# Attention scores of a head pair on two 64-row tiles of TensorE's array, in place of 96 stacked rows with zero keys

### What does this kernel compute?

```python
q = _apply_rope((x @ wq.T + bq).reshape(B, S, H, D).transpose(0, 2, 1, 3), cos, sin)
k = _apply_rope((x @ wk.T + bk).reshape(B, S, KV, D).transpose(0, 2, 1, 3), cos, sin)
scores = jnp.einsum('bhqd,bhkd->bhqk', q, jnp.repeat(k, G, axis=1))
scores = jnp.where(causal[None, None, :, :], -jnp.inf, scores)
attn = jax.nn.softmax(scores / sqrt(D), axis=-1)
out = jnp.einsum('bhqk,bhkd->bhqd', attn, v)
```

### Which lines change?

Head 0 of a pair moves to rows 0 to 47 and head 1 to rows 64 to 111, in `qs` and in `ks`; only `ks[:, 0]` is used, and it holds the keys twice, once for each half. A score product reads 48 rows (49 with the row of maxima) in place of 96 (98). The zero fills of `ks` go. The mask of a diagonal unit is added by four products of 64 rows, two for each head, in place of one product of 128 rows per bank; a narrow unit no longer has both heads in one bank. In the main loop the two score products of a pair are issued one behind the other, and the weighted sum and the units, which stood behind each block, stand behind the pair. `max_rows` stands ahead of the pair whose bank it uses.

```diff
-PAIR = 2 * STACK
-SHIFT = PAIR
-ROWS = PAIR + 2
+HALF_ROWS = P // 2
+SHIFT = STACK
+ROWS = STACK + 1
...
-    return {"ident": sb("ident", [P, P]), "identb": sb("identb", [P, P], BF16), "future": sb("future", [P, P], BF16),
+    return {"ident": sb("ident", [P, P]), "identb": sb("identb", [P, 2 * P], BF16), "future": sb("future", [P, 2 * P], BF16),
...
-        sp.dma_start(f32(kept["ks"][STACK * half:STACK * half + STACK, half, :, c * CW:c * CW + CW]),
+        sp.dma_start(f32(kept["ks"][HALF_ROWS * half:HALF_ROWS * half + STACK, 0, :, c * CW:c * CW + CW]),
...
-    sp.dma_start(f32(kept["qs"][STACK * half:STACK * half + STACK, pairs, c * CW:c * CW + CW]),
+    sp.dma_start(f32(kept["qs"][HALF_ROWS * half:HALF_ROWS * half + STACK, pairs, c * CW:c * CW + CW]),
...
-            sp.wait_ge(k_zero, 3)
             sp.wait_ge(shift_copied, 16)
-            sp.dma_start(f32(ks[SHIFT:SHIFT + 2, :, :, :]), scratch["shift"]).then_inc(kept["shift_in"], 16)
+            for half in range(2):
+                row = HALF_ROWS * half + SHIFT
+                sp.dma_start(f32(ks[row:row + 1, 0, :, :]), scratch["shift"]).then_inc(kept["shift_in"], 16)
...
+            def mask_tables():
+
+                nc.gpsimd.memset(identb[:, :], 0.0).then_inc(tables, 1)
+                nc.gpsimd.memset(future[:, :], 0.0).then_inc(tables, 1)
+                pool.wait_ge(tables, 2)
+                nc.gpsimd.affine_select(out=identb[:, :], in_=identb[:, :], compare_op=ALU.not_equal, fill=1.0,
+                                        base=HALF_ROWS, pattern=[[-1, 2 * P]], channel_multiplier=1).then_inc(tables, 1)
+                nc.gpsimd.affine_select(out=future[:, :], in_=future[:, :], compare_op=ALU.is_ge, fill=MASKED,
+                                        base=HALF_ROWS, pattern=[[-1, 2 * P]], channel_multiplier=1).then_inc(tables, 1)
...
-            nc.gpsimd.memset(f32(ks[:, 0, :, :]), 0.0).then_inc(k_zero, 1)
...
-            nc.vector.memset(f32(ks[:, 1, 0:KV - 1, :]), 0.0).then_inc(k_zero, 1)
-            nc.vector.memset(f32(ks[:, 1, KV - 1, :]), 0.0).then_inc(k_zero, 1)
...
 def unit_scores(ps, bank, u):
 
-    width = u[3]
-    if 2 * width <= CW:
-        return ps[:, bank, 0:2 * width].rearrange("p (h k) -> p h k", h=2)
-    return ps[:, bank:bank + 2, 0:width]
+    return ps[:, bank:bank + 2, 0:u[3]]
+
+
+def score_rows(i, rows):
+
+    return slice(HALF_ROWS * (i % 2), HALF_ROWS * (i % 2) + rows)
 
 
 def unit_products(nc, kept, scores, n, u):
@@ -563,17 +570,17 @@
     qs, ks, identb, future = (kept[m] for m in ("qs", "ks", "identb", "future"))
     g, (qt, pair, k0, width) = ITEMS[n][0], u
     diagonal = k0 + width == (qt + 1) * P
-    one_bank = diagonal and 2 * width <= CW
     for half in range(2):
-        mm_ = nc.tensor.matmul(scores[:, half, :], qs[0:PAIR, 2 * g + pair, qt * P:qt * P + P],
-                               ks[0:PAIR, half, g, k0:k0 + width],
-                               start=not (one_bank and half), stop=not diagonal)
-        if diagonal and not one_bank:
-            mm_ = nc.tensor.matmul(scores[:, half, width - P:width], identb[:, :], future[:, :],
-                                   start=False, stop=True)
-    if one_bank:
-        mm_ = nc.tensor.matmul(scores[:, :, width - P:width], identb[:, :],
-                               future[:, None, :].to_broadcast([P, 2, P]), start=False, stop=True)
+        rows = score_rows(half, STACK)
+        mm_ = nc.tensor.matmul(scores[:, half, :], qs[rows, 2 * g + pair, qt * P:qt * P + P],
+                               ks[rows, 0, g, k0:k0 + width], start=True, stop=not diagonal)
+    if diagonal:
+        for part in range(2):
+            for half in range(2):
+
+                rows, at = slice(HALF_ROWS * half, HALF_ROWS * half + HALF_ROWS), HALF_ROWS * (1 + half - part)
+                mm_ = nc.tensor.matmul(scores[:, half, width - P:width], identb[rows, at:at + P], future[rows, at:at + P],
+                                       start=False, stop=bool(part))
     return mm_
...
-    return G * (groups_before(n) + rows_tile(n)) + G - 1
+    return G * (groups_before(n) + rows_tile(n)) + G // 2
...
-                    sp.dma_start(f32(qs[SHIFT + half:SHIFT + half + 1, 2 * g:2 * g + 2, c * CW:c * CW + CW]),
+                    row = HALF_ROWS * half + SHIFT
+                    sp.dma_start(f32(qs[row:row + 1, 2 * g:2 * g + 2, c * CW:c * CW + CW]),
...
-                    for i in range(G):
-                        u = G * k + i
-                        if (u == rows_block(n) and n + 1 < NI) or u == 0:
-                            pe.wait_ge(mt_done, n + (2 if u else 1))
-                            if u == 0:
-
-                                pe.wait_ge(unit_done, FIRST_ROWS_UNIT + 2)
-                        elif u >= len(BANKS_S):
-                            pe.wait_ge(exp_done, u - len(BANKS_S) + 1)
-                        nc.tensor.matmul(ps[:, score_bank(u), off:CW], ks[0:ROWS, i % 2, g, kt * P:kt * P + P],
-                                         qs[0:ROWS, 2 * g + i // 2, c * CW + off:c * CW + CW],
-                                         start=True, stop=True).then_inc(score_ready, 1)
-                        if u + 1 == rows_block(n) and n + 1 < NI:
+                    for first in range(0, G, 2):
+                        if G * k + first == rows_block(n) and n + 1 < NI:
                             max_rows(n + 1)
-                        if i == 2 and k >= LAG:
+                        for i in (first, first + 1):
+                            u = G * k + i
+                            if (u == rows_block(n) and n + 1 < NI) or u == 0:
+                                pe.wait_ge(mt_done, n + (2 if u else 1))
+                                if u == 0:
+
+                                    pe.wait_ge(unit_done, FIRST_ROWS_UNIT + 2)
+                            elif u >= len(BANKS_S):
+                                pe.wait_ge(exp_done, u - len(BANKS_S) + 1)
+                            rows = score_rows(i, ROWS)
+                            nc.tensor.matmul(ps[:, score_bank(u), off:CW], ks[rows, 0, g, kt * P:kt * P + P],
+                                             qs[rows, 2 * g + i // 2, c * CW + off:c * CW + CW],
+                                             start=True, stop=True).then_inc(score_ready, 1)
+                        if first and k >= LAG:
                             weigh(k - LAG)
-                        for m, unit in PLACED.get((n, j, i), ()):
-                            max_unit(m, *unit)
-                        if (n, j, i) in OWN_OUT_AT:
-                            out_unit(OWN_OUT_AT[n, j, i])
+                        for i in (first, first + 1):
+                            for m, unit in PLACED.get((n, j, i), ()):
+                                max_unit(m, *unit)
+                            if (n, j, i) in OWN_OUT_AT:
+                                out_unit(OWN_OUT_AT[n, j, i])
...
-        "shift_rows": np.repeat(np.eye(2, dtype=np.float32), KV * S, axis=1).reshape(2, 2, KV, S),
+        "shift_rows": np.ones((1, KV, S), np.float32),
...
```

More of the change, by code:

```diff
@@ L159, in phase_a1 @@
         w_abs, w_bw, w_bt, w_hi, w_lo = sem("w_abs"), sem("w_bw"), sem("w_bt"), sem("w_hi"), sem("w_lo")
-        const, fixed, k_zero = sem("const"), sem("fixed"), sem("k_zero")
+        const, fixed, tables = sem("const"), sem("fixed"), sem("tables")
         x_in = [sem(f"x_in{c}") for c in range(NC)]
@@ L219, in _ @@
             nc.gpsimd.memset(ident[:, :], 0.0).then_inc(fixed, 1)
-            nc.gpsimd.memset(future[:, :], 0.0).then_inc(fixed, 1)
             nc.gpsimd.memset(half[:, :], -0.5).then_inc(fixed, 1)
-            pool.wait_ge(fixed, 3)
+            pool.wait_ge(fixed, 2)
             nc.gpsimd.affine_select(out=ident[:, :], in_=ident[:, :], compare_op=ALU.not_equal, fill=1.0,
                                     base=0, pattern=[[-1, P]], channel_multiplier=1).then_inc(fixed, 1)
-            nc.gpsimd.affine_select(out=future[:, :], in_=future[:, :], compare_op=ALU.is_ge, fill=MASKED,
-                                    base=0, pattern=[[-1, P]], channel_multiplier=1).then_inc(fixed, 1)
+            def mask_tables():
[6 more added lines that the diff above has]
+                                        base=HALF_ROWS, pattern=[[-1, 2 * P]], channel_multiplier=1).then_inc(tables, 1)
             def norm_scales(c):
@@ L252, in _ @@
             norm_scales(1)
+            mask_tables()
             pool.wait_ge(const, CONSTS)
             nc.gpsimd.tensor_tensor(bsum[:, :], brow[:, 0, :], brow[:, 1, :], ALU.add).then_inc(fixed, 1)
-            pool.wait_ge(fixed, 7)
+            pool.wait_ge(fixed, 5)
             add_biases(0)
@@ L279, in more_weights @@
                     nc.scalar.activation(wabs_out[:, k, :], wb[:, k, :], ACT.Abs, accum_out=wabs[:, k, :]).then_inc(w_abs, 1)
-                act.wait_ge(fixed, 5)
-                nc.scalar.activation(identb[:, :], ident[:, :], ACT.Copy).then_inc(w_hi, 1)
```

(13 more changed lines are left out.)

### What did one profiled run look like?

One profiled execution on the slowest core, in us unless ns is written; L12 is line 12 of the kernel. 1 busy time (PEld: TensorE's weight loads), 2 busy tenths in 40 slices (PEclk: granted clock), 3 DMA queues, 4 the chain that ended last, 5 costly groups with the idle time before them and its releaser, 6 DMA issues. The chain is left out here.

```text
span 365.0 us, 4743 instructions; the slowest of 8 cores (360.7 to 365.0 us)
## 1 busy us (share of the span) xinstructions
PE 316.4 (87%) x1758; PEld 220.1 (60%) x1758; DVE 254.4 (70%) x326; ACT 177.9 (49%) x331; POOL 154.3 (42%) x130
## 2 busy tenths in 40 slices
PE   0775968999999999989999875998799977899996
PEld 0465756665555555545544434887677765788885
DVE  5967755658896785854435989699969999932113
ACT  1414210323577685737876651564279922463321
POOL 5335610001352502803402665559735766675430
PEclk9998975559999999969999995999999999999999
DMA  7835799760000102002220101312142130002001
GB/s 182 197 89 133 193 185 268 131 188 0 4 0 2 58 0 60 0 2 58 54 67 0 54 6 44 73 57 81 38 115 49 44 82 2 0 0 59 0 2 57
DMA packets 14618, 24.03 MB, mean 66 GB/s; under 512 B 2770, under 2 KB 5842, under 8 KB 14594
## 3 DMA queue, kind: packets, MB, share of 16 engines
q1 hardware_dynamic: 14596, 23.74, 25.6%
HBM read 19.21 MB, written 4.52 MB: 65 GB/s over the span
## 5 line engine op out<-in xcount | busy, mean ns | idle before, releaser
L586 DVE TENSOR_REDUCE kept_mx<-t_ps 128x2 f32<-128x1024 f32 x64 | 63.0, 1019 | 23.3 <-PE t_ps L568 21.1
L979 ACT ACTIVATE t_pr<-t_ps 128x512 f32<-128x512 f32 (+3 forms) x128 | 49.5, 438 | 45.4 <-PE t_ps L1066 44.3
L1066 PE MATMUL t_ps<-kept_qs,kept_ks 98*128 98x512 f32 (+3 forms) x192 | 63.2, 398 | 2.9 <-ACT t_pr L979 2.1
L568 PE MATMUL t_ps<-kept_ks,kept_qs 96*128 96x512 f32 (+3 forms) x176 | 60.6, 426 | 4.7 <-DVE kept_mx L586 4.4
L943 POOL TENSOR_SCALAR_AFFINE_SELECT t_pr<-t_pr 128x512 f32<-128x512 f32 x32 | 21.5, 673 | 102.1 <-ACT t_pr L979 102.1
L1066 PEld LDWEIGHTS t_ps<-kept_qs,kept_ks 98*128 98x128 f32 x192 | 36.3, 204 | 23.8 <-ACT t_pr L979 15.5
L568 PEld LDWEIGHTS t_ps<-kept_ks,kept_qs 96*128 96x128 f32 x176 | 34.8, 221 | 25.3 <-DVE kept_mx L586 16.8
L1264 POOL TENSOR_TENSOR b_fl<-b_gg,b_fh 128x512 fp32r<-128x512 f32 x23 | 34.9, 1516 | 29.9 <-ACT b_fh L1317 29.8
L976 ACT ACTIVATE t_pr<-t_ps,kept_prefix 128x512 f32<-128x512 f32 x64 | 39.3, 689 | 15.0 <-PE t_ps L1066 14.5
L1044 PE MATMUL t_ps<-t_pr,kept_vv 128*32 128x512 f32 (+3 forms) x384 | 42.9, 520 | 1.8 <-POOL t_pr L943 1.5
L1496 DVE TENSOR_TENSOR b_gg<-b_ps,b_gg 128x512 f32<-128x512 f32 x24 | 16.3, 678 | 35.0 <-ACT b_gg L1310 35.0
(11 more groups left out here) (223 smaller groups left out, 713.4 us busy)
## 6 DMA issues: line engine op xcount, KB each, us to landing
kept_qs<-q_scratch SPq DMA_DIRECT2D x4, 576.0 KB, 8.8
q_scratch<-a_qh SPq DMA_DIRECT2D x4, 512.0 KB, 6.8
early_stage<-in_w_swiglu SPq DMA_DIRECT2D x4, 512.0 KB, 3.8
early_stage<-in_gu_codes SPq DMA_DIRECT2D x8, 256.0 KB, 2.6
early_stage<-in_gu_scales SPq DMA_DIRECT2D x64, 32.0 KB, 2.0
kept_ks<-k_scratch SPq DMA_DIRECT2D x4, 384.0 KB, 6.3
a_xb<-in_x SPq DMA_DIRECT2D x2, 512.0 KB, 8.5
q_scratch<-a_ql SPq DMA_DIRECT2D x4, 256.0 KB, 6.9
```

The source lines that it names most:

```text
L568: mm_ = nc.tensor.matmul(scores[:, half, :], qs[0:PAIR, 2 * g + pair, qt * P:qt * P + P], ks[0:PAIR, half, g, k0:k0 + width], start=not (o ...
L586: return nc.vector.tensor_reduce(dst, scores, AX_X, ALU.max)
L979: nc.scalar.activation(pr[:, k % P_SLOTS, i, off:CW], ps[:, score_bank(G * k + i), off:CW], ACT.Exp, scale=float(D) ** -0.5).then_inc(exp_ ...
L1066: nc.tensor.matmul(ps[:, score_bank(u), off:CW], ks[0:ROWS, i % 2, g, kt * P:kt * P + P], qs[0:ROWS, 2 * g + i // 2, c * CW + off:c * CW + ...
```

### How fast was the old version?

| | before |
|---|---|
| median of 2 runs | 366.63 us (366.21 to 367.05) |
| profiled execution, its own time | 366.69 us |
| its span on the slowest core (core 2) | 365.0 us |
| PE busy | 316.4 us (87%), 1758 matmuls |
| PEld (weight loads) busy | 220.1 us |
| DVE busy | 254.4 us (70%) |
| ACT busy | 177.9 us (49%) |
| POOL busy | 154.3 us (42%) |

### What happened to the run time?

New time over old: 1.1225, so slower.

| | before | changed |
|---|---|---|
| median | 366.28 us (364.97 to 367.61, 10 runs) | 413.57 us (407.96 to 422.83, 11 runs) |
| ratio | | 1.1225 (95% interval 1.1167 to 1.1283): slower |
| profiled execution, its own time | 366.69 us | 417.77 us |
| its span, slowest core | 365.0 us | 416.1 us (core 0) |
| granted clock, mean of all cores and runs | 0.94 | 0.78 |

The kernel became 12% slower. The changed kernel scatters more than the one before, as its cores lose and regain the clock at different moments; the ratio rests on its undisturbed runs alone.

The account below looks back on a forecast made before the run. The prediction took TensorE, the fullest engine in attention, as the bound: 14 us saved, less 7 for the shift row, plus 1 for dropped memsets and a smaller shift row, gives 8 us off the path: 358.5 us, range 349 to 369.

Parts of the forecast that it names:

- Pairs run side by side: Attention stage: two heads on separate row halves overlap, so a pair costs about 0.48 instead of 0.73 us.
- 14 us saved on TensorE: Attention stage: of at most 33 us from overlapping pairs, a third of 17 (scores) and half of 16 (maxima) arrive.
- only a third of the saving on the score pairs: Score products in attention: a third of 17 us counted, as each waits for its own exponential, 0.69 us apart.
- 7 us for the shift row: Before the pair needing its bank: TensorE waits for exponentials and the row's copy, about 1 us more for seven items.
- a falling clock: Attention stage: staggered pairs and TensorE's lower share drop the clock towards 0.5, about 376 us; slower by over 2%: 0.12.
- VectorE and ScalarE as next limit: Attention stage: the two evacuating engines have some 5 us in 20 in hand and become the next limit.

### Why was the prediction wrong?

The main cause: the change made TensorE lose its clock. Its mean granted clock fell from 0.94 to 0.78, in the attention stage to the lower level of 1.2 GHz for most of the time. The same work of attention (from the transposes of one item's maxima to those of the next) took one core of the changed kernel 35.4 us at the low clock and another core of the same execution 23.5 us at the full clock; the kernel before took 23.3 us. 44 of the 51 us between the two profiled spans lie inside attention. The clock fell through two parts together. Score products on 64-row tiles, with their 64-row masks, in the old order cost only 3 us on the slowest core (370.2 against 366.8 us, clock 0.88) and gained 3 us on the median core (the median span over all cores and runs). The new order with full products cost 20 us by the medians, 12 us in its fastest run (386.7 and 379.1 us, clock 0.93). Together they cost 47 us, at 0.78: some 24 us more than the sum of the two medians, and 28 us more by the median core. That the clock is the lever, and not the work, was shown by issuing the products for the maxima twice: 398.9 us in place of 413.6, with the clock at 0.87.

Point by point:

- **Pairs run side by side: right.** The prediction concluded this from the four column tiles of the weighted sum. At the low clock a pair of 512 columns takes 0.79 us and one product alone 0.79 us; at the full clock a pair takes 0.50 us where it took 0.73. The Trainium skill, "TensorE: Matmul & The Clock Gate", Part 3, says that tiles on different row groups run concurrently; the trace agrees.
- **14 us saved on TensorE: a little high, and right only for a full clock.** With tiles and the old order, three parts of the stage that ran at the full clock in both kernels took 20.8, 19.9 and 9.7 us in place of 23.3, 20.7 and 10.8. That is 8% less, or some 11 us over the whole stage (an estimate). In the measured run of that kernel 3 us of it remained on the median core, as its clock came back later: where all eight cores of the kernel before were at 1.00, from about 90 to 115 us, its cores were at 0.51 to 0.80. The prediction counted only a third of the saving on the score pairs, as the second product of a pair waits for its exponential; such waits occur, but how much they cost was not measured apart.
- **7 us for the shift row: right in kind and somewhat high. Nothing else for the order: a missing term.** The trace of the changed kernel has seven waits of TensorE for the copy of the row, one for each item, as forecast, with 4.7 to 5.2 us in all. But the order alone cost 12 to 20 us. At the full clock four parts of the stage took it 8.7 us longer than the kernel before, although the seven waits of the whole stage come to 5.1 us; and in the early part its clock came back later. The sum had no term for the weighted sum and the units moving behind whole pairs, nor for that. The loop before fed ScalarE one block at a time, with TensorE's other work in between.
- **The clock had no term in the sum: the step that failed.** The prediction named a falling clock as its way to the slower side, with 376 us and a chance of 0.12; the kernel took 413.6. The sum took the time that TensorE would save as a gain and set nothing against it for what less array work does to the clock. As the way to a lower clock the prediction named a lower share of TensorE; the share of its busy time stayed at 87%, and the clock fell all the same. At the full clock the changed kernel as a whole was no faster either, 23.5 against 23.3 us in the same part of the stage, as the order took away what the tiles gave. The clock stands in the trace of the kernel before: ahead of the stage it was at 0.50 for some 25 us, and it came back only once attention ran. With score products on tiles that return came later, or did not last. With both heads' products on one tile, one after the other, on 48 rows each, the clock was 0.70 and the time 472.4 us, though TensorE was busy for 19.3 to 20 of 20 us. With serial products on 96 rows in the same order it was 0.93, and there TensorE held the full clock in stretches in which it was busy for 17.5 to 18.1 of 20 us. The same Trainium skill page, Part 1, says that the lower level is the default and that activity releases it. The measured rows agree in that adding products raised the clock, but the busy column did not tell which level was granted.
- **VectorE and ScalarE as next limit: not reached.** Their single operations kept their length, and in the middle of the stage their busy time fell from 15 and 14 us in 20 to some 8 to 12 and 9 to 11.

Left open: how the loss is shared between fewer rows filled, overlap that shortens the streaming, and short pauses, since all act through the clock and each core loses it at its own time. Also open is whether the low clock of the kernel with both heads on one tile owes anything to its masks, which were on that tile as well. With full-row masks beside tiled scores the clock was 0.72, so such masks do not bring it back; 64-row masks beside 96-row scores were not run.

### What carries over to other kernels?

Before splitting TensorE's products into concurrent row tiles, read the granted clock around the stage: if it has been at its lower level just before, array work that the split takes away may be what brings the clock back, and TensorE's busy share will not tell, as it read 88 to 100% at either clock in the middle of the stage. Compare the same piece of work between two marks in the trace, at the same clock, before and after: here that separates the 12 us that the clock took in one piece from the 0.2 us that the change took. Change the tiles and the order of the loop in separate steps, since by the medians each alone cost 3 and 20 us here and both together 47. Where other engines are fed block by block, keep TensorE's long pieces between the blocks, and keep something between a row that another engine must copy and the product that waits for it.

### What did the runs show of the hardware?

- A kernel can get faster by more work for the array: 192 additional matmul records brought 15 us (398.9 against 413.6 us) through the clock, 0.87 against 0.78.
- The same part of the stage took one core 35.4 us at a granted clock of 0.50 and another core of the same execution 23.5 us at 1.00.
- Serial products on 48 rows of a 64-row tile, with masks on that tile too, went with a mean clock of 0.70; serial products on 96 rows in the same order, with masks of 128 rows, with 0.93.
- Cores of one execution differ widely once the clock is on the edge: in one execution of the changed kernel their spans go from 382.9 us at a clock of 0.85 to 415.2 us at 0.74.
- Putting the masks on 128 rows between products of 64 rows cost 22 us over 64 units (436.0 against 413.6 us); at the same low clock it was 7.1 us in five parts of the stage, and the rest came by the clock.
